# Experts' first products: one float32 product against three float32r products of split operands

## The chip, the core and the metric

The kernel runs on one core of one Trainium2 chip. Its time is the device time of one execution in microseconds. Engines of the core work beside each other and meet at semaphores: TensorE (PE; its weight loads are shown as PEld), VectorE (DVE), ScalarE (ACT), GpSimd (POOL), and SyncE (SP), which here only issues DMAs.

## What is computed

Two layers. The first adds causal attention and a mixture of eight experts to `x`, the second adds relative-position attention with 16 heads and a low-rank mixture, each with a modulated layer norm ahead of it. `x` is 2 x 1024 x 128, all in float32. The change is in the experts of the first layer:

```python
N = B * T                              # 2048 rows
C = ceil(1.5 * N / E)                  # 384 slots for each of E = 8 experts
buf = zeros(E, C, D).at[chosen_e, pos_c].add(x_flat * kept)        # D = 128
h = gelu(einsum('ecd,edf->ecf', buf, w1) + b1[:, None, :])         # F = 512
eo = einsum('ecf,efd->ecd', h, w2) + b2[:, None, :]
y = eo[chosen_e, pos_c] * (chosen_p * kept)[:, None]
```

## The kernel before

Each engine has its own program, written out by hand; their order is the order of the code, and every dependence is a wait on a named semaphore, `ev("...")`. Nothing else schedules the work. The stages follow each other: first attention (to about 78 us of the span), router and scatter, experts (from 108 to 154 us), gather, then the second attention in 128 slots of about 5.6 us, and the low-rank mixture at the end.

**Ahead of the experts.** GpSimd writes each of the 2048 rows to its slot in memory with 16 indirect DMAs (`scatter`, line 761), eight for each half of the batch, the second eight once the second half's numbers are known (`slot_places`, line 1174). When all have landed SyncE loads the slots of the eight experts back, one DMA each (line 666). In that time TensorE computes the second layer's modulation and bias vectors (lines 1631, 1471, 1478) and fills its time with products of the identity (`keep_clock`, line 1456). ScalarE takes the bias vectors out of PSUM (`vec_out`, line 939) and the modulation (`mod_out`, line 883). SyncE stores the bias vectors in memory (line 662) and later loads strips of them. `w1` (128 x 8 x 512) has lain in SBUF since the start.

**The experts.** For expert e, TensorE turns its three tiles of 128 slots into PSUM (`turn_slots`, line 1664, in the bank CX or MI). VectorE copies them to `slotT` (`slots_out_of_bank`, line 1288). TensorE multiplies: four products of 128 x 384, one for each quarter of the 512 hidden columns, into four PSUM half banks `four_sc` (line 1679). ScalarE applies Gelu to each quarter (line 959) and writes it to `gelu`, which has two buffers in the tile `probsT`. TensorE then runs the second products, 12 of 128 x 128 into `PT` (line 1690), and VectorE adds `b2` (line 1296). The order on TensorE is a round for each e: first products of e, transposes of e + 2, second products of e - 1. Each of the four first products waits only for the Gelu of the same quarter of the expert before. SyncE stores each expert's rows, and when all are stored GpSimd gathers them.

**Names.** `E` = 8, `FC` = 4 quarters, `CAP` = 384, `CT` = 3. The tile regions are shared over time: `first` and `qk0` are the same memory, so are `probsT` (with its view `tmp`) and `qk1`, and `rows_mod` and `masked`. `rows0` is a view of `first`; `mask0` one of `raw_qk`. `passes` is `((0, 0), (1, 0), (0, 1))`: high by high, low by high, high by low, the three products that the last stage already uses on split operands (lines 1745 and 1774). `link` makes the next instruction of the same engine wait for this one. Semaphores of the change's surroundings: `pv0` counts the first attention's context products, `h_turned` the transposes of normed rows, `hidden_full` the first products, `expert_full` the second ones, `slots_turned` and `slotT_ready` the slots' way from PSUM.

## Time and profile before

| | us |
|---|---|
| runs, median of 3 | 940.33 |
| lowest and highest | 938.63, 941.22 |
| the profiled execution's own time | 938.76 |
| its span, first to last instruction | 937.0 |
| TensorE busy | 897.0 |
| VectorE, ScalarE, GpSimd busy | 582.7, 642.7, 306.6 |
| mean granted TensorE clock, share of full | 0.98 |

The page names groups of instructions by line, engine and operation, with the tile written before the arrow and those read behind it. A float32 product stands as two records on TensorE, a transpose and a float32r or bf16 product as one. The timeline merges instructions of a group that follow each other without a gap: its time runs from the first start to the last end, so that groups overlap a little; start to start is the better measure of what a block takes. Ends of matmuls are modelled. In the chain of waits each piece is what released the next.

### The profile page before, as it was taken

To read this page: it belongs to the slowest core of one execution; us is meant where nothing else is said; L and a number is where in the kernel's file an instruction comes from. 1 tells how busy PE (TensorE), PEld (TensorE's weight loads), DVE (VectorE), ACT (ScalarE), POOL (GpSimd) and SP (SyncE) were. 2 spreads that over 40 slices of the span, in tenths; PEclk is the share of its full clock that TensorE was granted. 3 is DMA by queue.
4 is the path that set the end of the run, shared out by engine and by line. 5 is a ranking of instruction groups with operands and counts; after the bars stand their busy time and mean duration, and the time that the engine had idled before them with its cause. 6 is when DMAs were issued, how large, how long until landed. Compare 5 with 4: busy or idle time off the path is not lost.

```text
span 937.0 us, 25427 instructions
## 1 busy us (share of the span) xinstructions
PE 897.0 (96%) x10209; PEld 661.7 (71%) x10209; DVE 582.7 (62%) x1352; ACT 642.7 (69%) x1094; POOL 306.6 (33%) x393
## 2 busy tenths in 40 slices
PE   7999995699999999999999999999999999999988
PEld 5687784376677777767777777767677777776777
DVE  6557112685656666666666666666666666667895
ACT  4552332487887877878878788787887887877343
POOL 4233802543333234241423223232414232225220
PEclk8998898799999999999999999999999999999999
DMA  8400532100020002002000200110020002000001
GB/s 241 162 2 23 171 127 57 32 1 2 2 94 2 3 17 79 2 2 94 2 3 1 94 2 2 50 46 2 2 95 1 2 2 41 3 2 2 1 12 34
DMA packets 27128, 35.48 MB, mean 38 GB/s; under 512 B 6042, under 2 KB 21716, under 8 KB 26836
## 3 DMA queue, kind: packets, MB, share of 16 engines
q1 hardware_dynamic: 25988, 31.76, 10.5%
q0 software_dynamic: 1024, 2.10, 0.8%
q8 instruction: 82, 1.34, 0.6%
q14 instruction: 34, 0.28, 0.1%
HBM read 28.48 MB, written 5.37 MB: 36 GB/s over the span
## 4 chain that ended last, share of the span: by engine, by line
PE 88%; DVE 6%; issue 2%; DMA 1%; ACT 1%; POOL 1%; SPq 0%; DVEq 0%; ACTq 0%; POOLq 0%
PE CX L448 24%; PE SC L411 19%; PE PT L431 15%; PE MI L392 6%; PE MI L390 3%; PE CX L467 3%; PE PT L1690 2%; PE SC L1679 2%; PE SC L1774 2%; PE SC L1540 1%; PE CX L1788 1%; PE SC L1456 1%; PE MI L467 1%; PE PT L1550 1%; PE MI L1563 1%
## 5 line engine op out<-in xcount | busy, mean ns | idle before, releaser
L570 DVE CUSTOM_DVE_ANT_0 soft<-SC,strips 128x1024 f32<-128x1024 f32 x256 | 303.3, 1222 | 76.7 <-PE SC L411 76.7
L531 ACT ACTIVATE soft<-soft,nmax 128x1024 f32<-128x1024 f32 x256 | 294.2, 1150 | 1.8 <-DVE nmax L570 1.8
L448 PE MATMUL CX<-PTs,V 128*64 128x256 f32 x2048 | 244.7, 381 | 0.0
L516 ACT COPY PTs<-PT 128x1024 f32<-128x1024 f32 x128 | 129.6, 1013 | 134.7 <-PE PT L431 134.7
L411 PE MATMUL SC<-qk 64*128 64x512 f32 x1536 | 209.6, 404 | 3.2 <-DVE nmax L570 1.5
L448 PEld LDWEIGHTS CX<-PTs,V 128*64 128x64 f32 x2048 | 142.8, 137 | 92.8 <-issue 35.2
L431 PEld LDWEIGHTS PT<-ident,soft 64*128 64x128 f32 x4096 | 158.5, 138 | 68.0 <-issue 28.6
L578 DVE COPY PTs<-PT 128x512 f32<-128x512 f32 x128 | 88.6, 692 | 159.8 <-PE PT L431 159.8
L431 PE MATMUL PT<-ident,soft 64*128 64x64 f32 x4096 | 175.6, 225 | 2.7 <-ACT PTs L516 2.4
L411 PEld LDWEIGHTS SC<-qk 64*128 64x128 f32 x1536 | 135.8, 186 | 27.3 <-issue 1.7
L617 POOL TENSOR_TENSOR x<-x,wo_out 128x256 f32<-128x256 f32 x64 | 47.4, 741 | 205.3 <-DVE wo_out L587 205.3
L358 POOL CAST qk<-raw_qk 128x512 fp32r<-128x512 f32 x60 | 36.8, 613 | 237.1 <-ACT raw_qk L334 237.1
L360 POOL TENSOR_TENSOR qk<-raw_qk,qk 128x512 fp32r<-128x512 f32 x60 | 77.8, 1296 | 4.8
L523 ACT COPY PTs<-PT 128x512 f32<-128x512 f32 x128 | 74.1, 579 | 0.3 <-PE PT L431 0.2
L392 PE MATMUL MI<-hT,wpair 128*64 128x512 f32 x244 | 65.7, 617 | 0.0
L531 ACT ACTIVATION_READ_ACCUMULATOR soft<-soft,nmax 128x1 f32 x256 | 49.4, 193 | 0.0
L620 POOL TENSOR_TENSOR x<-x,wo_out 128x256 f32<-128x256 f32 x64 | 46.8, 732 | 5.0
L467 PE MATMUL CX<-wog,ctxs 64*128 64x128 f32 x256 | 42.4, 286 | 0.1
L467 PE MATMUL MI<-wog,ctxs 64*128 64x128 f32 x256 | 42.4, 286 | 0.0
L959 ACT ACTIVATE probsT<-SC,cols 128x384 f32<-128x384 f32 x32 | 18.6, 582 | 29.6 <-PE SC L1679 28.1
L1017 ACT ACTIVATE probsT<-SC,cols 128x512 f32<-128x512 f32 x32 | 21.9, 691 | 20.4 <-PE SC L1774 20.4
L334 ACT ACTIVATE raw_qk<-MI 128x512 f32<-128x512 f32 x60 | 35.2, 586 | 0.3 <-PE MI L392 0.3
(281 smaller groups left out, 991.3 us busy)
## 6 DMA issues: line engine op xcount, KB each, us to landing
strips<-bias_vec SPq DMA_DIRECT2D x8, 1920.0 KB, 8.7
arena<-in_L_ffn_w SPq DMA_DIRECT2D x1, 2048.0 KB, 12.5
slots_in<-arena SPq DMA_DIRECT2D x1, 1536.0 KB, 9.6
arena<-slots_in SPq DMA_DIRECT2D x8, 192.0 KB, 4.0
slots_out<-arena SPq DMA_DIRECT2D x8, 192.0 KB, 2.0
x<-in_L_attn_x SPq DMA_DIRECT2D x2, 512.0 KB, 4.4
out<-x SPq DMA_DIRECT2D x4, 256.0 KB, 2.3
arena<-in_L_wmod SPq DMA_DIRECT2D x2, 384.0 KB, 5.7
```

What stands on the lines that cost most here:

```text
L360: pool.tensor_tensor(qk[u % 2][:, k + 1, at], raw_qk[:, c % 2, :], qk[u % 2][:, k, at].bitcast(F32), ALU.subtract).then_inc(ev("low_out"), 1)
L392: ins = pe.matmul(bank[mine, :], wpair[:, p % 2, "qk".index(kind), mine], rhs, start=True, stop=True)
L411: ins = pe.matmul(SC[hd][:, k * CK:(k + 1) * CK], qk[u % 2][mine, qp, i * P:(i + 1) * P], qk[u % 2][mine, kp, k * CK:(k + 1) * CK], start= ...
L431: ins = pe.transpose(PT[r][:, t * DK:(t + 1) * DK], soft[mine, n % RING, hd, t * P:(t + 1) * P], ident[mine, mine])
L448: ins = pe.matmul(CX[hd * DK:(hd + 1) * DK, 0:2 * P], V1[:, vb, t, hd * DK:(hd + 1) * DK], PTs[:, g % 2, hd, t, :], start=(t == 0), stop=( ...
L467: ins = pe.matmul(dst, ctxs[mine, g % 4, t * P:(t + 1) * P], wog[mine, u % B, u // B, :], start=(hd == 1 or (g == GROUPS - 1 and t == 0)), ...
L516: act.copy(turned_out(n, 0), turned_in(0)).then_inc(ev("ptA_out"), 1)
L523: act.copy(turned_out(n, 1)[:, 1, :, :], PT[1][:, :].rearrange("p (t q) -> p t q", t=TB)).then_inc(ev("ptB_half"), 1)
L531: act.activation(soft[:, n % RING, hd, :], soft[:, n % RING, hd, :], ACT.Exp, bias=nmax[:, j:j + 1], scale=-1.0, accum_out=rsum[:, hd, n % ...
L570: dve.tensor_tensor_reduce(soft[:, n % RING, hd, :], SC[hd][:, :], strips[:, u // B % 2, hd, i * P:i * P + S], 1.0, 3.4e38, ALU.add, ALU.m ...
L578: dve.tensor_copy(turned_out(n, 1)[:, 0, :, :], PT[0][:, :].rearrange("p (t q) -> p t q", t=TB)).then_inc(ev("ptB_out"), 1)
L617: pool.tensor_tensor(x[:, t0:t0 + 2, :], x[:, t0:t0 + 2, :], wo_out[:, g % 2, 1, :, :], ALU.add).then_inc(ev("x_half"), 1)
```

## The change

- `w1` is split once: ScalarE casts each expert's part to float32r (`w1_split[0]`, in `qk1`), VectorE subtracts that from the original (`w1_split[1]`, in `qk0`). ScalarE's casts wait for the load of `w1` and for the last context product, which still reads that memory as `tmp`; VectorE's subtractions wait for GpSimd's and TensorE's last reads of `rows0` and for the casts.
- The turned slots are split too: a rounded copy and a subtraction into `masked`, two buffers, in the place of the copy to `slotT`. From the third expert on this waits for the first products of two experts back.
- Each first product becomes three float32r products that accumulate in PSUM. TensorE waits for the split of `w1` where it waited for its load.
- `gelu` moves from `probsT` to `hT` and `probs`; the gates' scratch moves to `raw_qk`.
- VectorE no longer waits there for the store of the bias vectors.

```diff
--- before.py
+++ after.py
@@ -133,7 +133,6 @@
 
         w1 = part(arena, 0, E * F).rearrange("p (e f) -> p e f", e=E)
         w2 = part(arena, 4096, E * F).rearrange("p (e c d) -> p e c d", e=E, c=FC)
-        slotT = part(arena, 8192, E * CAP)
         slot_rows = part(arena, 11264, E * CAP).rearrange("p (t d) -> p t d", t=E * CT)
         wmod = [part(arena, 14336, 768), part(arena, 15104, 768)]
         siluT = part(arena, 15872, 4)
@@ -163,6 +162,8 @@
         gbb = part(flat, 27 * P, E)
         h_ffn = [qk0[:, 0:2, :].rearrange("p a n -> p (a n)"), qk0[:, 2:4, :].rearrange("p a n -> p (a n)")]
 
+        w1_split = [w[:, :, :].rearrange("p a (h f) -> p (a h) f", f=F) for w in (qk1, qk0)]
+
         passes = ((0, 0), (1, 0), (0, 1))
 
         hot_wide = part(flat, 0, 8 * P).rearrange("p (j t d) -> p j t d", j=2, t=4)
@@ -172,7 +173,8 @@
         rows0 = first[:, 0:2, :].rearrange("p a (t d) -> p (a t) d", d=D)
         exps0 = (probs[:, 0, :], probs[:, 1, :], first[:, 2, :], first[:, 3, :])
         mask0 = raw_qk[:, :, :].rearrange("p a n -> p (a n)")
-        gelu = tmp[:, 0:24, :].rearrange("p (a c t) q -> p a c (t q)", a=2, c=FC)
+        gelu = [w[:, 0:FC * CAP].rearrange("p (c n) -> p c n", c=FC) for w in (hT, probs[:, :, :].rearrange("p a n -> p (a n)"))]
+        gate_scratch = mask0.rearrange("p (t d) -> p t d", d=D)
         act_r = tmp.rearrange("p (a c t) q -> p a c (t q)", a=2, c=FC)
         b2b = V1[:, 0, :, :]
         rt = V1[:, 1, 1:7, :].rearrange("p a (t e) -> p a t e", e=E)
@@ -776,17 +778,18 @@
             pool.wait_ge(ev("h_ready"), 6)
             link(pool.tensor_tensor(rows_mod[:, tiles(0), :], rows0[:, tiles(0), :], bc_tiles(mod[:, 0, 0, 2, :], TB), ALU.mult))
             link(pool.tensor_tensor(rows_mod[:, tiles(0), :], rows_mod[:, tiles(0), :], bc_tiles(mod[:, 0, 0, 1, :], TB), ALU.add))
+            pool.sem_inc(ev("rows_read"), 1)
             pool.wait_ge(ev("slots_zeroed"), 16)
             scatter(0)
             pool.wait_ge(ev("rows_mod_ready"), 1)
             scatter(1)
 
             pool.wait_ge(ev("mod_copied"), 4)
-            gate(1, 0, tmp[:, 24:30, :])
+            gate(1, 0, gate_scratch)
             pool.wait_ge(ev("ld_wo"), 16)
             for b in range(B):
                 pool.tensor_tensor(wog[:, b, :, :], woall[:, :, :], bc_tiles(mod[:, 1, b, 0, :], PAIRS), ALU.mult).then_inc(ev("wog_ready"), 1)
-            gate(1, 3, tmp[:, 24:30, :])
+            gate(1, 3, gate_scratch)
             pool.sem_inc(ev("mod1_ready"), 1)
 
             pool.wait_ge(ev("slots_stored"), 16 * E)
@@ -948,6 +951,10 @@
             norm_out(1, (1,))
             exp_logits0(0)
             exp_logits0(1)
+            act.wait_ge(ev("ld_w1"), 16)
+            act.wait_ge(ev("pv0"), NT)
+            for e in range(E):
+                act.copy(w1_split[0][:, e, :], w1[:, e, :]).then_inc(ev("w1_high"), 1)
             vec_out(2)
             vec_out(3)
             mod_out(1)
@@ -956,7 +963,7 @@
                     act.wait_ge(ev("hidden_full"), e * FC + c + 1)
                     if e >= 2:
                         act.wait_ge(ev("expert_full"), e - 1)
-                    act.activation(gelu[:, e % 2, c, 0:CAP], four_sc[c][:, 0:CAP], ACT.Gelu,
+                    act.activation(gelu[e % 2][:, c, 0:CAP], four_sc[c][:, 0:CAP], ACT.Gelu,
                                    bias=cols[:, e * FC + c:e * FC + c + 1]).then_inc(ev("gelu_out"), 1)
             for k in range(2):
                 act.wait_ge(ev("var_quarter"), k + 1)
@@ -1230,7 +1237,11 @@
             for b in range(B):
                 slot_weights(b)
             mod_columns(1)
-            dve.wait_ge(ev("vec_stored"), 16)
+            dve.wait_ge(ev("rows_read"), 1)
+            dve.wait_ge(ev("h_turned"), 8)
+            for e in range(E):
+                dve.wait_ge(ev("w1_high"), e + 1)
+                tt(w1_split[1][:, e, :], w1[:, e, :], w1_split[0][:, e, :].bitcast(F32), ALU.subtract).then_inc(ev("w1_low"), 1)
             dve.wait_ge(ev("ld_b2"), 16)
 
             def norm_scaled(some):
@@ -1284,8 +1295,13 @@
 
             def slots_out_of_bank(e):
 
+                bank = (CX, MI)[e % 2][:, 0:CAP]
                 dve.wait_ge(ev("slots_turned"), e + 1)
-                dve.tensor_copy(slotT[:, e * CAP:(e + 1) * CAP], (CX, MI)[e % 2][:, 0:CAP]).then_inc(ev("slotT_ready"), 1)
+                if e >= 2:
+                    dve.wait_ge(ev("hidden_full"), FC * (e - 1))
+                dve.tensor_copy(masked[:, e % 2, 0, 0:CAP], bank).then_inc(ev("slot_high"), 1)
+                dve.wait_ge(ev("slot_high"), e + 1)
+                tt(masked[:, e % 2, 1, 0:CAP], bank, masked[:, e % 2, 0, 0:CAP].bitcast(F32), ALU.subtract).then_inc(ev("slotT_ready"), 1)
 
             for e in range(2):
                 slots_out_of_bank(e)
@@ -1666,7 +1682,7 @@
 
             turn_slots(0)
             turn_slots(1)
-            pe.wait_ge(ev("ld_w1"), 16)
+            pe.wait_ge(ev("w1_low"), E)
             pe.wait_ge(ev("ld_w2"), 16)
             pe.wait_ge(ev("mod_copied"), 4)
             pe.wait_ge(ev("vec_ready"), 4)
@@ -1676,8 +1692,10 @@
                     for c in range(FC):
                         if e >= 1:
                             pe.wait_ge(ev("gelu_out"), (e - 1) * FC + c + 1)
-                        mm(four_sc[c][:, 0:CAP], w1[:, e, c * P:(c + 1) * P], slotT[:, e * CAP:(e + 1) * CAP],
-                           start=True, stop=True).then_inc(ev("hidden_full"), 1)
+                        for m, (wp, hp) in enumerate(passes):
+                            ins = mm(four_sc[c][:, 0:CAP], w1_split[wp][:, e, c * P:(c + 1) * P], masked[:, e % 2, hp, 0:CAP],
+                                     start=(m == 0), stop=(m == 2))
+                        ins.then_inc(ev("hidden_full"), 1)
                     if e + 2 < E:
                         turn_slots(e + 2)
                 if e >= 1:
@@ -1687,7 +1705,7 @@
                         pe.wait_ge(ev("expert_out"), d - 1)
                     for t in range(CT):
                         for c in range(FC):
-                            ins = mm(PT[d % 2][:, t * P:(t + 1) * P], gelu[:, d % 2, c, t * P:(t + 1) * P], w2[:, d, c, :],
+                            ins = mm(PT[d % 2][:, t * P:(t + 1) * P], gelu[d % 2][:, c, t * P:(t + 1) * P], w2[:, d, c, :],
                                      start=(c == 0), stop=(c == FC - 1))
                     ins.then_inc(ev("expert_full"), 1)
             pe.wait_ge(ev("gelu_out"), E * FC)
```

On ScalarE the casts stand between the router's exponentials (944, now 947) and the second pair of bias vectors (939, now 942). Before, from the last bias vector of the first pair on:

```order
L939 ACTIVATE arena<-SC 16x512 [waits s_vec_full]
L875 ACTIVATE hT<-SC,modc 128x512 [waits s_h_turned] x2
L944 ACTIVATE V<-V 128x64 [waits s_logits_shifted] x2
L939 ACTIVATE arena<-PT 16x512 [waits s_vec_full]
L939 ACTIVATE arena<-SC 16x512 [waits s_vec_full]
L883 COPY mod<-SC 128x512 [waits s_mod_full] x2
L959 ACT_TABLE_LOAD
```

The same place on ScalarE in the changed kernel:

```order
L942 ACTIVATE arena<-SC 16x512 [waits s_vec_full]
L878 ACTIVATE hT<-SC,modc 128x512 [waits s_h_turned] x2
L947 ACTIVATE V<-V 128x64 [waits s_logits_shifted] x2
L957 CAST qk<-arena 128x512 [waits s_pv0,s_ld_w1]
L957 CAST qk<-arena 128x512 x7
L942 ACTIVATE arena<-PT 16x512 [waits s_vec_full]
L942 ACTIVATE arena<-SC 16x512 [waits s_vec_full]
L886 COPY mod<-SC 128x512 [waits s_mod_full] x2
L966 ACT_TABLE_LOAD
```

What moved: two bias vectors, the two copies of the modulation and the table load for Gelu now stand behind eight casts.

On VectorE the place is the start of the expert stage (arena here is `slotT`, later the output rows). Before:

```order
L1097 TENSOR_SCALAR modc<-MI 128x2x2
L1288 COPY arena<-CX 128x384 [waits s_slots_turned,s_ld_b2,s_vec_stored]
L1288 COPY arena<-MI 128x384 [waits s_slots_turned]
L1288 COPY arena<-CX 128x384 [waits s_slots_turned]
L1296 TENSOR_TENSOR arena<-PT,V 128x384 [waits s_expert_full]
L1288 COPY arena<-MI 128x384 [waits s_slots_turned]
```

VectorE in the changed kernel, from the same instruction on:

```order
L1104 TENSOR_SCALAR modc<-MI 128x2x2
L1244 TENSOR_TENSOR qk<-arena,qk 128x512 [waits s_w1_high,s_h_turned,s_rows_read]
L1244 TENSOR_TENSOR qk<-arena,qk 128x512 [waits s_w1_high] x7
L1302 CAST masked<-CX 128x384 [waits s_slots_turned,s_ld_b2]
L1304 TENSOR_TENSOR masked<-CX,masked 128x384 [waits s_slot_high]
L1302 CAST masked<-MI 128x384 [waits s_slots_turned]
L1304 TENSOR_TENSOR masked<-MI,masked 128x384 [waits s_slot_high]
L1302 CAST masked<-CX 128x384 [waits s_hidden_full,s_slots_turned]
L1304 TENSOR_TENSOR masked<-CX,masked 128x384 [waits s_slot_high]
L1312 TENSOR_TENSOR arena<-PT,V 128x384 [waits s_expert_full]
```

What moved: eight subtractions stand ahead of the first slots, and each expert's slots take a second instruction, which waits for the first.

## Rows read from the trace of the kernel before

**Rows 1.** the page's part 4: shares of the span by engine, along the chain

```profile
PE 88%; DVE 6%; issue 2%; DMA 1%; ACT 1%; POOL 1%; SPq 0%; DVEq 0%; ACTq 0%; POOLq 0%
```

**Rows 2.** the chain in order of time: start us, us, what

```profile
103.29 2.23 DMA slots_in<-rows_mod,arena
...
106.02 3.08 DMA arena<-slots_in
...
118.40 2.58 PE SC L1679 x8
...
154.00 0.57 DVE arena L1296
```

**Rows 3.** TensorE timeline, experts: start us, us, then line, tiles, shapes, count

```profile
98.88 7.73 PE L1456 MATMUL PT<-ident 128*128 128x128 f32 x60
108.31 0.52 PE L1664 MATMUL CX<-ident,arena 128*128 128x128 f32 x3 [1.70 <-DMA arena<-slots_in]
109.14 0.55 PE L1664 MATMUL MI<-ident,arena 128*128 128x128 f32 x3 [0.32 <-DMA arena<-slots_in]
109.67 2.82 PE L1679 MATMUL SC<-arena 128*128 128x384 f32 x8
112.32 0.49 PE L1664 MATMUL CX<-ident,arena 128*128 128x128 f32 x3
...
115.56 2.84 PE L1690 MATMUL PT<-arena,probsT 128*128 128x128 f32 x24
118.24 2.75 PE L1679 MATMUL SC<-arena 128*128 128x384 f32 x8
```

**Rows 4.** timeline of TensorE, late float32r products of 512 columns

```profile
921.07 3.00 PE L1745 MATMUL SC<-qk,w_parts 128*128 128x512 f32 x12
923.91 5.63 PE L1774 MATMUL SC<-masked,w_parts 128*128 128x512 f32 x24
929.38 0.61 PE L1788 MATMUL CX<-woall,probsT 128*128 128x128 f32 x4
```

**Rows 5.** timeline of VectorE, ahead of the stage and in it

```profile
83.94 1.23 DVE L1226 TENSOR_TENSOR rows_mod<-first,mod 128x1024 f32<-128x1024 f32 x1
...
95.65 0.15 DVE L1097 TENSOR_SCALAR modc<-MI 128x4 f32<-128x4 f32 x1
108.96 0.56 DVE L1288 COPY arena<-CX 128x384 f32<-128x384 f32 x1 [13.16 <-PE CX L1664]
...
118.44 0.56 DVE L1296 TENSOR_TENSOR arena<-PT,V 128x384 f32<-128x384 f32 x1 [5.03 <-PE PT L1690]
```

**Rows 6.** timeline of ScalarE, ahead of the stage and in it

```profile
90.51 0.26 ACT L944 ACTIVATE V<-V 128x64 f32<-128x64 f32 x1 [2.68 <-DVEq L1154]
...
97.42 0.59 ACT L883 COPY mod<-SC 128x512 f32<-128x512 f32 x1 [3.01 <-PE SC L1478]
...
110.59 2.52 ACT L959 ACTIVATE probsT<-SC,cols 128x384 f32<-128x384 f32 x4 [9.58 <-PE SC L1679]
```

**Rows 7.** groups of ScalarE by line and shape: count, busy us, mean ns

```profile
L1008 ACT CAST lowrank<-MI 128x512 fp32r<-128x512 f32 x4 | 2.3, 586 | 10.5 <-PE MI L1754 10.5
...
L903 ACT ACTIVATE first<-first,nmax 128x512 f32<-128x512 f32 x1 | 0.7, 721 | 1.6 <-DVE nmax L1114 1.6
```

**Rows 8.** DMA issues: tiles, queue, count, KB each, median us to landing

```profile
bias_vec<-arena SPq DMA_DIRECT2D x1, 128.0 KB, 2.7
```

**Rows 9.** lines 1383, 761 (min/median/max ns), GpSimd timeline at 899

```profile
L1383 DVE TENSOR_TENSOR probsT<-probsT x16: 677/691/1753, 881.9 to 930.3; 128x512 f32<-128x512 f32 x16
...
L761 POOL DMA_INDIRECT slots_in<-rows_mod,arena x16: 958/958/1242, 78.5 to 103.3; - x16
...
899.02 1.59 POOL L824 TENSOR_TENSOR qk<-hT,qk 128x512 fp32r<-128x512 f32 x1
```

**Rows 10.** line 1456 in two stretches: length, busy us (count), granted clock

```profile
77.00:83.50 6.50, 4.79 (x22) 4.80 (x23) 0.50 0.09 30
101.00:106.60 5.60, 5.60 (x51) 5.42 (x49) 1.00 0.14 47
```

## What I predict, before the changed kernel has run

> **What bounds the kernel now.** I read the page first: the chain that ended last is TensorE for 88% of the span [rows 1]. The edit sits in the expert stage, so next I read the chain in order of time there. It reaches the stage through the scatter's last landing (103.29 + 2.23 us) and the load of the slots (106.02 + 3.08 us), stays on TensorE for every product, and leaves at 154.00 with the last output addition [rows 2]. The reader should see two things. A microsecond taken from the products there is a microsecond of the kernel, since all that follows hangs on that last addition. And work on ScalarE and VectorE that ends before about 108.3 us, when the first slots are turned [rows 3], is hidden by the scatter, which is GpSimd's and the DMA's.
>
> In the stage TensorE repeats one round: a block of first products (line 1679), three transposes (1664), twelve second products (1690). A block takes 2.58 us [rows 2]; it is four float32 products recorded as eight, 0.3225 us a record. The second products of one expert run from 115.56 to 118.24, 24 records at 0.1117 us [rows 3]. So a float32 record costs (0.3225 - 0.1117)/256 = 0.00082 us a column and 0.006 us on top.
>
> **Part 1: the products.** Removed: 4 float32 products of 384 columns per expert, 2.58 us. Added: 12 float32r products of 384 columns. The trace has float32r only at 512 columns: 24 of them start at 923.91 and the next line starts at 929.38, 0.2279 us each, one record per product; the 12 of line 1745 take 2.84 us (921.07 to 923.91), which is 12 x 0.2279 and 0.10 left over for the change from float32 [rows 4]. A float32r product is one record where float32 has two, and I take half of the float32 slope for it, 0.00041 us a column, which leaves 0.2279 - 512 x 0.00041 = 0.018 fixed and gives 384 x 0.00041 + 0.018 = 0.175; scaling the whole with the columns would give 0.171. I take **0.175 us**, the dearer of two close readings. The block becomes 12 x 0.175 + 0.10 = 2.20 us, 0.38 less than 2.58. The bounds: 0.1645 if the fixed part is float32's (0.158 + 0.006), with no cost for the change of type, gives 1.97; 0.2279, if it does not shrink with the columns at all, gives 2.83.
>
> The Trainium skill's page "FP8 and Floating Point Precision", section TensorE Precision Notes, counts true FP32 as four passes through the array and the reduced kind as a shortened read; by that count three products cost three quarters, 1.94 us a block, and the saving would be 0.64. The float32 rows agree with four passes (0.645 us a product against 4 x 384/2.4 = 640 ns), the float32r rows run 7% over one pass (0.2279 against 213 ns), and the sum goes by the rows.
>
> **Part 2: the split of the slots.** VectorE copied the turned slots of an expert in one instruction, 0.56 us (108.96) [rows 5]. Now it is a rounded copy and a subtraction that waits for it; a 384-wide two-input operation out of PSUM takes 0.56 us too (118.44). For the first expert nothing covers the second one. The copy ends at 109.52 and TensorE started the products at 109.67 [rows 3], 0.15 later; now the subtraction ends near 110.10 and the products start at 110.25, **0.58 us later**. This is the only new exposed wait. The first block itself took 2.65 us (109.67 to 112.32); now about 2.27, so it ends at 112.52, 0.20 later than before. From the second expert on the pair is hidden: VectorE does it right after the output addition of an earlier expert, and TensorE wants it a round later, 4.9 us or more; 0.56 + 0.56 + 0.56 us fit. Queued behind it on VectorE is only the next output addition, which the products read two rounds on. The new wait on the products that last read the buffer (two experts back) is met by then.
>
> Does the Gelu become the bound? Four take 2.52 us (110.59) [rows 6]; a round is 2.20 + 3 x 0.11 (the transposes) + 2.68 = 5.2 us. Even without second products between (experts 0 and 1) the fourth Gelu of expert 0 ends near 113.7, and the product that waits for it starts near 114.5. No.
>
> **Part 3: the split of w1.** ScalarE makes 8 casts of 512 columns, placed after the last router exponential (90.51 + 0.26) and ahead of two vector copies and the two copies of the modulation (97.42) [rows 6]. A cast from SBUF to float32r is not in the trace; a 512-wide cast out of PSUM takes 0.586, an exponential from SBUF 0.721 [rows 7]. I take 0.62, nearer to the first since it has no accumulator: 5.0 us, done at 95.8 (95.5 to 96.5). The two vector copies at 0.59 follow, to 97.0 (97.7 at most), so the modulation copy is late by 0.3 us at worst, and TensorE asks for it at 109.6. Behind the vector copies hangs SyncE's store of the bias vectors, 2.7 us to landing [rows 8]: done by 100.5, and SyncE goes on only when the scatter has landed, 105.5. VectorE's 8 subtractions (512 wide, both inputs in SBUF, 0.69 us median [rows 9]) start after 95.80 [rows 5] and end at 101.3, with 8 us to spare before TensorE waits for them; only if every one took the slowest row's 1.75 us would they end at 109.8 and the split of the first slots start 0.85 late. I cost them at nothing; the scatter covers them. The dropped wait for the bias store, the moved scratch of the gates, the flag that the rows were read and the activations' new places cost nothing: same instructions, same counts.
>
> **Sum.** Against the profiled execution (938.76 us, span 937.0): seven blocks save 7 x 0.38 = 2.66, the first expert loses 0.20, together **-2.5 us**, all on the chain, so 936.3 for it. That execution lies 1.6 under the median of the runs (940.33), and the same difference is taken from the median: **937.8 us**. A measurement of this kernel tells about 0.3%, 2.8 us, from no change: the forecast is a gain that just fails to count.
>
> **Rivals.**
> - *The fixed part of float32r goes away at 384 columns.* For it: float32 has only 0.006 us on top. Against: all the float32r blocks of the trace show 0.228. Blocks of 1.97 save 7 x 0.61, the first ends even: -4.3, **936.0 us**.
> - *The clock falls at the stage's start.* TensorE's filler ends at 106.61, then there are two short groups of transposes, and the products now start 0.58 later [rows 3]. The granted clock was 0.50 (1.2 GHz) from 77.0 to 83.5; a record of the filler there took 4.79/22 = 0.218 us against 5.60/51 = 0.110 at 1.00 [rows 10]; that fall came after a stretch of small products. Against: before, the clock stayed at 1.00 through a gap nearly as long. If it falls for the same 6.6 us, half of it, 3.3, is lost: **941.1 us**.
> - *A float32r product doesn't shrink with its columns*, because something per product (its weight load) sets the 0.228. Against: float32 second products follow each other at 0.112 with the same load. Blocks of 2.83 lose 0.25 each, and the first 0.8: +2.6, **942.9 us**.
> - *Slower: the subtractions of w1 hold up the scatter.* They run from 95.8 to 101.3, in the middle of the second half of the scatter, which is on the chain. For it: line 1383, an addition with both inputs in SBUF, takes 0.677 alone and up to 1.753 while GpSimd computes, and GpSimd's own line 824 took 1.59 at that moment [rows 9]. Against: lines 1226 and 1227 have two SBUF inputs as well (83.94 on, 1.23 us [rows 5]), and the scatters issued beside them took the same 0.958 as all the others [rows 9]. If GpSimd stood still for all eight, the slots would come 8 x 0.69 = 5.5 us later: **943.3 us**; the kernel is slower than before once more than 2.5 us of it is lost.
>  The Trainium skill, "SBUF — State Buffer", section Who interferes with whom, has this as a rule: a VectorE instruction with two SBUF inputs and a GpSimd operation that reads SBUF exclude each other for a whole instruction. The rows of lines 1383 and 824 agree, those of 1226 and the scatter do not.
> - *The change doesn't do what it says*, the products still run in two records: line 1745 has one record per float32r product, so I leave it no chance worth a number.
>
> **How the numbers follow.** Forecast 0.58 (its own range 937.0 to 938.6), fixed part gone 0.13, clock 0.13, no shrinking 0.04, scatter 0.06, anything else 0.06. The line for faster is 937.5: the cheap rival and some 0.22 of the forecast's own spread lie below it, 0.36 with a little of the rest. Slower needs 943.2: the scatter rival and a third of the rest, 0.08. Within 0.3% 0.56. The range runs from 935.6 to 941.3: it takes in the forecast, the cheap rival and the clock.
>
> **What would show it.** Right: blocks of first products start to start 2.1 to 2.3 us with 12 records at 0.17 to 0.18; the first at about 1.9 us after the first transposes, where it was 1.36; the round 5.2 instead of 5.6 (2.58 + 0.33 + 2.68); the chain still on TensorE from 109 to 151; ScalarE's casts over by 96.5 and VectorE's subtractions by 102; scatter issues at 0.958. Wrong: records at 0.163 or 0.228, scatter issues that stretch, a granted clock under 1.00 between 108 and 118, waits for Gelu or for the slots in the middle of the stage.

## The result, and the profile after

| | before | changed |
|---|---|---|
| median of 20 runs each, us | 938.62 | 936.00 |
| lowest and highest | 937.08, 941.22 | 934.59, 939.96 |
| ratio, with its 95% interval | | 0.9976 (0.9967 to 0.9986) |
| the profiled execution | 938.76 | 938.53 |
| its span | 937.0 | 936.8 |

The change takes 0.24% off, 2.3 us by the ratio, 2.6 by the medians: less than the 0.3% that counts, though the interval lies wholly below 1. The profiled execution of the changed kernel is among its longest (five of the twenty took 938.5 us or more), so it shows what eats the gain.

TensorE's timeline in the stage, changed kernel; it answers to [rows 3] (1680 the transposes, 1696 the first products, 1708 the second ones):

```profile
100.98 6.95 PE L1472 MATMUL PT<-ident 128*128 128x128 f32 x60
109.36 0.52 PE L1680 MATMUL CX<-ident,arena 128*128 128x128 f32 x3 [1.43 <-DMA arena<-slots_in]
109.87 0.55 PE L1680 MATMUL MI<-ident,arena 128*128 128x128 f32 x3
111.28 3.88 PE L1696 MATMUL SC<-masked,qk 128*128 128x384 f32 x12 [0.86 <-DVE masked L1304]
...
117.75 2.84 PE L1708 MATMUL PT<-arena,hT 128*128 128x128 f32 x24
120.35 2.34 PE L1696 MATMUL SC<-masked,qk 128*128 128x384 f32 x12
122.53 0.49 PE L1680 MATMUL CX<-ident,arena 128*128 128x128 f32 x3
122.86 2.84 PE L1708 MATMUL PT<-arena,probs 128*128 128x128 f32 x24
125.46 2.34 PE L1696 MATMUL SC<-masked,qk 128*128 128x384 f32 x12
```

Read it in three places. A settled round goes from 120.35 to 125.46, 5.11 us: the block of twelve products takes 2.18, the second products 2.60. Before, that was 2.58 and 2.68 (115.56 to 118.24), a round of 5.59. So a round saves 0.48. But the first block stands at 3.88 instead of 2.34, and the first transposes start at 109.36 instead of 108.31.

The chain of waits in order of time tells where the second came from:

```profile
94.27 0.95 POOL slots_in L763
...
98.06 1.32 POOL slots_in L763
99.38 0.30 issue
99.68 1.50 POOL slots_in L763
101.18 0.31 issue
101.48 1.50 POOL slots_in L763
102.98 0.30 issue
103.29 0.96 POOL slots_in L763
```

Before, the sixteen issues of the scatter took 0.958 at the median, and all of the second half did. Here three take 1.32, 1.50 and 1.50, together 1.45 more. In VectorE's timeline the subtractions of w1 ran at just that time, and the split of the slots follows:

```profile
97.85 4.91 DVE L1244 TENSOR_TENSOR qk<-arena,qk 128x512 fp32r<-128x512 f32 x8
109.98 0.56 DVE L1302 CAST masked<-CX 128x384 fp32r<-128x384 f32 x1 [7.23 <-PE CX L1680]
110.58 0.56 DVE L1304 TENSOR_TENSOR masked<-CX,masked 128x384 fp32r<-128x384 f32 x1
```

The windows view shows what the first block met (busy us of each engine, then the granted clock, DMA share, GB/s): a granted clock of 0.50, which is 1.2 GHz, where it was 1.00 in the kernel before. First changed, then before:

```profile
111.40:114.80 3.40, 3.40 (x11) 3.40 (x12) 0.76 (x2) 1.53 (x3) 3.40 (x2) 0.50 1.03 270
```

```profile
109.30:115.00 5.70, 5.70 (x22) 3.48 (x22) 1.34 (x3) 3.70 (x7) 5.70 (x4) 1.00 1.06 336
```

The page's part 4 has POOL at 2% of the chain where [rows 1] had 1%, and TensorE at 87%.

### The profile page after: what moved, and what is told of

It reads as the page before. It is cut to its first block, busy times and chain, and to the rows that moved or that the text cites. A ratio compares the mean times of both kernels' runs of the same rounds, so it can differ in the third digit from the quotient of the medians.

```text
span 936.8 us, 25524 instructions
## 1 busy us (share of the span) xinstructions
PE 897.6 (96%) x10241; PEld 668.6 (71%) x10241; DVE 592.0 (63%) x1368; ACT 645.7 (69%) x1102; POOL 308.1 (33%) x393
## 3 DMA queue, kind: packets, MB, share of 16 engines
q0 software_dynamic: 1024, 2.10, 0.7%
## 4 chain that ended last, share of the span: by engine, by line
PE 87%; DVE 6%; POOL 2%; issue 2%; DMA 1%; ACT 1%; SPq 0%; DVEq 0%; ACTq 0%; POOLq 0%
PE CX L450 24%; PE SC L413 19%; PE PT L433 15%; PE MI L394 6%; PE MI L392 3%; PE CX L469 3%; PE PT L1708 2%; PE SC L1696 2%; PE SC L1792 2%; PE SC L1556 1%; PE CX L1806 1%; PE SC L1472 1%; POOL probsT L799 1%; POOL slots_in L763 1%; PE PT L1566 1%
## 5 line engine op out<-in xcount | busy, mean ns | idle before, releaser
L469 PEld LDWEIGHTS CX<-wog,ctxs 64*128 64x128 f32 x256 | 33.9, 190 | 0.8 <-issue 0.7
```

What stands on the lines that cost most here:

```text
L469: ins = pe.matmul(dst, ctxs[mine, g % 4, t * P:(t + 1) * P], wog[mine, u % B, u // B, :], start=(hd == 1 or (g == GROUPS - 1 and t == 0)), ...
```

## One measure for all the runs

A run's time also holds what the clock does elsewhere. In the executions that were profiled the second half of the scatter starts (ninth issue) at 94.3 to 94.8 us when the clock was 0.50 from about 77 to 84, and at 91.3 to 92.2 when it stayed up there: 3 us that no edit here touches. (In e3_after_scatter and g1_one_input it was down for the half of that time, and the ninth issue came at 92.8 and 92.7; f2_early_late, at 93.4, delays it by its own edit.) So the stage is measured from that ninth issue, in five lengths, all from the timelines: to the start of the sixteenth issue; to the first transposes; from there to the first products; from there to the end of the last output addition; and, of TensorE, from the filler's end to the first products. The last column is what follows the stage, to the end of the span.

| profiled execution | 16th issue | transposes | to products | rest | filler to products | behind the stage |
|---|---|---|---|---|---|---|
| before | 8.85 | 13.87 | 1.36 | 44.89 | 3.1 | 782.4 |
| changed | 10.28 | 15.08 | 1.92 | 42.59, fell | 3.4 | 782.9 |
| e1_split_alone | 9.20 | 13.99 | 1.39 | 44.83 | 1.6 | 783.4 |
| e2_one_product | 9.18 | 14.10 | 1.92 | 30.83 | 2.3 | 783.5 |
| e3_after_scatter | 10.35 | 15.42 | 1.92 | 43.39, fell | 4.8 | 781.7 |
| e4_forms | 10.78 | 16.25 | 1.92 | 42.58, fell | 4.0 | 783.5 |
| g1_one_input | 9.09 | 14.12 | 1.92 | 42.43, fell | 3.5 | 782.9 |
| f2_early_late | 8.83 | 13.81 | 1.92 | 40.92 | 2.0 | 783.5 |
| e6_high_first | 9.66 | 14.48 | 1.33 | 41.12 | 1.6 | 784.4 |
| e7_clock | 10.28 | 15.43 | 1.89 | 41.04 | | 782.3 |
| f8_three_clock | 8.83 | 15.44 | 1.89 | 41.01 | | 782.4 |
| f9_all | 8.84 | 15.58 | 1.47 | 41.03 | | 783.5 |
| f10_short_fill | 8.84 | 13.80 | 1.33 | 41.10 | | 783.0 |
| f5_before_clock | 8.83 | 15.11 | 1.55 | 44.82 | | 782.3 |

"fell" marks a granted clock of 0.50 in the first blocks. The filler column is empty where filler also stands between the transposes. Behind the stage the length goes with the clock too: it is 781.7 to 782.4 where the granted clock did not fall again after 175 us, 782.9 to 783.0 where it fell once near 190 (changed, g1_one_input, f10_short_fill), 783.4 to 783.5 where it fell once between 896 and 914, and 784.4 where it did both (e6_high_first).

## The experiments

**The split of w1 by itself (e1_split_alone).**

```diff
-dve.tensor_copy(masked[:, e % 2, 0, 0:CAP], bank) ... (and its subtraction)
+dve.tensor_copy(slotT[:, e * CAP:(e + 1) * CAP], (CX, MI)[e % 2][:, 0:CAP]).then_inc(ev("slotT_ready"), 1)
...
-for m, (wp, hp) in enumerate(passes): mm(..., w1_split[wp][...], masked[...])
+mm(four_sc[c][:, 0:CAP], w1[:, e, c * P:(c + 1) * P], slotT[:, e * CAP:(e + 1) * CAP], ...)
```

> The change's split of w1 alone (8 casts on ScalarE, 8 subtractions on VectorE) and all its moved scratch, but the slots are copied once and the first products are the four float32 products of the kernel before. Theory A (the subtractions hold up the scatter): three scatter issues beside them take 1.3 to 1.5 us instead of 0.96, the first slots are turned 1.0 to 1.4 us later than before, the rounds are 5.6 us as before, and the kernel is 1.0 to 1.4 us slower than the kernel before (ratio about 1.0013). Rival B (the split is covered, and the later start came from something else): the scatter's issues stay at 0.96 and the time is that of the kernel before within 0.3 us.

Measured: ratio to before 1.0010 (0.9997 to 1.0023), medians 939.18 against 938.21. In its trace one issue stretched, to 1.31 us, and then the subtractions gave way: single ones took 743 ns where the changed kernel's longest is 693.

```profile
L1245 DVE TENSOR_TENSOR qk<-arena,qk x8: 677/688/743, 98.4 to 102.7; 128x512 fp32r<-128x512 f32 x8
```

The contention is real, its size is not fixed: 0.35 us of issues here, 1.45 in the changed kernel. That isn't due to the edit: e2_one_product, below, whose program is the changed kernel's up to the first products, has one stretched issue of 1.31 and seven of 0.96. By the time alone A and B are not told apart, since the interval (0.3 us less to 2.2 more) holds both; the trace speaks for A with the smaller price.

**One product of three (e2_one_product).** The other two are left out.

```diff
-for m, (wp, hp) in enumerate(passes): mm(..., w1_split[wp][...], masked[:, e % 2, hp, 0:CAP], start=(m == 0), stop=(m == 2))
+mm(..., w1_split[0][...], masked[:, e % 2, 0, 0:CAP], start=True, stop=True)
```

> Only the product of the two high parts is made, so two thirds of the first products are left out, and the output is less exact; the splits stay. Theory A (TensorE is the chain and a float32r product of 384 columns costs 0.1746 us): a block is 4 products in 0.70 us and a round falls from 5.11 to 5.11 - 8 x 0.1746 = 3.71 us, so the kernel is 8 x 1.40 = 11.2 us faster than the changed kernel, some 13.4 faster than the kernel before. Rival B (part of a round is another engine's: four Gelus take 2.5 us, two slot operations and an output addition 1.7 us): TensorE waits inside the round, the round stays at or over 4.1 us and the gain over the changed kernel is under 8 us.

Measured: ratio 0.9859 (0.9841 to 0.9877), 925.58 against 938.21, 12.6 us. Its round:

```profile
116.15 0.95 PE L1695 MATMUL SC<-masked,qk 128*128 128x384 f32 x4
116.94 0.49 PE L1680 MATMUL CX<-ident,arena 128*128 128x128 f32 x3
117.26 2.84 PE L1706 MATMUL PT<-arena,probs 128*128 128x128 f32 x24
119.86 0.95 PE L1695 MATMUL SC<-masked,qk 128*128 128x384 f32 x4
```

3.71 us, to the hundredth what A says, without an idle gap. B falls for a settled round: TensorE is its chain, and a float32r product of 384 columns is worth (5.11 - 3.71)/8 = 0.175 us of it. The gain over the changed kernel was to be 11.2 and is 10.4 by the medians, 11.0 by the ratios. One round shows why it is less: the four products of the second expert, with no second products ahead of them, took 1.60 us instead of 0.79, because three of them waited for Gelu, whose four instructions come only every 0.47 us.

```profile
112.00 0.19 PEld L1695 LDWEIGHTS SC<-masked,qk 128*128 128x128 f32 x1 [0.22 <-ACT hT L966]
112.47 0.19 PEld L1695 LDWEIGHTS SC<-masked,qk 128*128 128x128 f32 x1 [0.28 <-ACT hT L966]
```

**Subtractions behind the scatter (e3_after_scatter).**

```diff
 scatter(1)
+pool.sem_inc(ev("scatter_issued"), 1)
...
+dve.wait_ge(ev("scatter_issued"), 1)
 for e in range(E): (the subtractions)
```

> The changed kernel, with VectorE's eight subtractions of w1 made to wait until GpSimd has issued the whole scatter. Theory A (the subtractions stretch the scatter): all sixteen issues take 0.96 us, the first slots are turned 1.0 to 1.4 us earlier than in the changed kernel; the subtractions (8 x 0.60 = 4.8 us) now begin near 103.5 and end near 108.5, still ahead of the first slots, so the kernel is 1.0 to 1.4 us faster than the changed kernel, if nothing on GpSimd beside them stretches in turn (what it does after the scatter is not on the chain). Rival B (the issues stretch for another reason, the load of the DMA queues for one): the same issues stretch again, and the time is that of the changed kernel within 0.5 us.

Measured: 0.9982 (0.9968 to 0.9996), 937.28, and issues of 1.38, 1.50 and 1.50. This run tests nothing of what it was made for: VectorE started at 95.87, released by GpSimd's queue, while the issues ran to 104.1.

```profile
95.87 4.90 DVE L1246 TENSOR_TENSOR qk<-arena,qk 128x512 fp32r<-128x512 f32 x8 [0.39 <-POOLq L786]
```

The flag stands behind eight issues in the program and went up while the fourth of them was still to start. Here, then, a flag of its own said that the queue had passed, not that the engine had done the work ahead of it.

**Which forms stretch an issue (e4_forms).** The added instructions wait for all casts and stand ahead of the modulation's columns.

```diff
+for e in range(4): tt(hT[...512], w1[:, e, :], w1_split[0][:, e, :].bitcast(F32), ALU.subtract)
+for b in range(2): tt(hT[...1024], w1[...], bc_tiles(mod[:, 0, 1, 2, :], TB), ALU.mult)
```

> A probe: ahead of the work of the split, VectorE makes four subtractions of the same operands with a plain float32 output into another buffer, then two products of 1024 elements with one broadcast operand (the form of the gates' lines, which did not stretch the scatter), and then the eight real subtractions. Nothing is left out, the extra results are overwritten later. Theory A1 (any VectorE operation with two dense SBUF inputs stretches a scatter issue): issues beside the four plain ones are 1.3 to 1.5 us too, those beside the broadcast ones 0.96. Theory A2 (the float32r output is what matters): only the issues beside the real eight stretch. Theory A3 (the place in the scatter matters, not the form): the same issues as in the changed kernel stretch, whichever form runs beside them.

One execution was measured, 937.64 us. GpSimd's timeline there, from the second issue of the half on, and VectorE's at two of them:

```profile
92.96 1.24 POOL L763 DMA_INDIRECT slots_in<-rows_mod,arena  x1 [0.30 <-issue]
94.51 1.14 POOL L763 DMA_INDIRECT slots_in<-rows_mod,arena  x1 [0.30 <-issue]
95.95 1.69 POOL L763 DMA_INDIRECT slots_in<-rows_mod,arena  x1 [0.30 <-issue]
97.95 0.96 POOL L763 DMA_INDIRECT slots_in<-rows_mod,arena  x1 [0.30 <-issue]
```

```profile
94.13 0.69 DVE L1242 TENSOR_TENSOR hT<-arena,qk 128x512 f32<-128x512 f32 x1
```

```profile
95.58 1.23 DVE L1244 TENSOR_TENSOR hT<-arena,mod 128x1024 f32<-128x1024 f32 x1
```

A2 falls (plain float32 outputs stretch too), and so does the part of A1 that spares the broadcast form: it gives the longest issue of all. A3 falls as well: the tenth and eleventh issues of the scatter, 0.96 in the changed kernel, are the first to stretch. What decides is when an issue starts. At 94.51 a subtraction had run since 94.13, 0.38 us; the issue took 0.19 too long, so its work began some 0.57 us after the subtraction's start. At 95.95 the 1024-wide product had run 0.37 us; the issue took 0.73 too long, which is 1.10 after that one's start. Each time the issue stood until the running instruction, less its last tenth of a microsecond, was over. The changed kernel agrees: subtractions 0.602 apart from 97.85 on, an issue at 98.06 that took 0.36 too long, again 0.57 after the start.

When the two start together either can come first. In f8_three_clock, below, subtractions started at 85.33 and the issue of 85.37 stretched, its work again beginning some 0.57 after that start (it is one of the first half's issues, for which nobody waits):

```profile
85.33 1.89 DVE L1239 TENSOR_TENSOR qk<-arena,qk 128x512 fp32r<-128x512 f32 x3
```

```profile
85.37 1.48 POOL L763 DMA_INDIRECT slots_in<-rows_mod,arena  x1 [0.30 <-issue]
```

In f2_early_late one started at 86.10, and the issue of 86.12 took 0.96.

**One input instead of two (g1_one_input).** The low parts of w1 are left out as zero.

```diff
-tt(w1_split[1][:, e, :], w1[:, e, :], w1_split[0][:, e, :].bitcast(F32), ALU.subtract)
+dve.tensor_scalar(w1_split[1][:, e, :], w1[:, e, :], 0.0, None, ALU.mult)
```

> The changed kernel, with VectorE's eight subtractions of w1 replaced by eight instructions of the same size and place with one SBUF input (a product with zero), so the low parts of w1 are left out as zero; TensorE's work is unchanged. Theory A (a scatter issue that begins while VectorE runs an instruction with two SBUF inputs stands until that instruction ends): with one input the issues are all 0.96 us, and the first slots are turned 13.8 us after the ninth scatter issue began, as in the kernel before (94.44 to 108.31 there 13.9, and 15.1 in the changed kernel), so the time is up to 1.4 us under the changed kernel's (934.6 to 935.6). Rival B (any traffic of VectorE beside the scatter, or the w1 reads themselves, stretches it): the issues beside the eight are 1.3 to 1.5 us again and the time is the changed kernel's.

Measured: 0.9973 (0.9958 to 0.9988). Two issues still took 1.08, the others 0.96; the sixteenth started 9.09 after the ninth and the transposes 14.12. The transposes are nearly A's, but one input is not free: the two long issues are the two that began beside the eight. Nor are they B's 1.3 to 1.5 us: this form is quick (418 ns) and over sooner, and held an issue up by 0.12 at most. The time did not follow (935.88; 934.6 to 935.6 expected); in the profiled execution the clock fell in the stage here as well.

**The split moved to idle time, five ahead of the router choice (f2_early_late).**

```diff
 vec_out(1)
+(ScalarE's eight casts, from behind exp_logits0(1))
...
 tt(rows_mod ...).then_inc(ev("rows_mod_ready"), 1)
+w1_low_part(7); w1_low_part(6); (waits for rows_read, h_turned); w1_low_part(0), (1), (2)
 router_choice(1)
...
 slots_out_of_bank(0); slots_out_of_bank(1)
+w1_low_part(3), (4), (5)
```

(TensorE waits for the first five parts ahead of the stage, and for one more ahead of each of experts 3 to 5.)

> The changed kernel with the split of w1 moved out of the scatter's second half: ScalarE's casts stand right after the two vector copies where ScalarE idled (79.4 to 85.6), VectorE makes the low parts of experts 7, 6, 0, 1, 2 ahead of the second router choice (idle from 86.6 to 90.1) and those of experts 3, 4, 5 after the split of the second expert's slots. Nothing is left out. Theory A (contention with the scatter costs 0.4 to 1.4 us on the chain): all eight issues of the second half take 0.96 us, the slots are turned 13.9 us after the first of these issues, and the kernel is 0.4 to 1.4 us faster than the changed kernel (934.6 to 935.6, ratio to the kernel before about 0.9965). Two issues of the first half may stretch instead (nobody waits for these). Rival B (the place of the split doesn't matter to the chain): the time is the changed kernel's, 936.0, or worse, because VectorE's router choice starts late: five times 0.60 us fill 3.0 of its 3.5 us of idle.

Measured: 0.9965 (0.9952 to 0.9978), 935.27. Eight issues of 0.96 in the second half and transposes at 13.81, as A has it; the clock did not fall in the stage. B's second half came true too. VectorE's subtractions and, behind the router choice, TensorE:

```profile
86.10 3.21 DVE L1240 TENSOR_TENSOR qk<-arena,qk 128x512 fp32r<-128x512 f32 x5
```

```profile
90.88 0.39 PE L1618 MATMUL CX<-arena 128*128 128x56 bf16 x7 [2.58 <-DVE arena L1166]
```

The logits were there at 88.0, the subtractions ended at 89.3, and TensorE's wait for the choice grew from 1.38 (in the changed kernel) to 2.58: 1.20 lost ahead of the scatter for 1.3 gained beside it. The idle time held three of them, not five; A had counted on 3.5 us of it, read in an execution with the clock down in that stretch.

**The products start on the rounded slots (e6_high_first).**

```diff
-pe.wait_ge(ev("slotT_ready"), e + 1)
+pe.wait_ge(ev("slot_high"), e + 1)
...
+if c == 0 and m == 2: pe.wait_ge(ev("slotT_ready"), e + 1)
```

> The changed kernel, with one wait moved: TensorE starts an expert's first products when the rounded slots are there and asks for their low part only ahead of the third product of the first block, since the first two products don't read it. Theory A (the exposed part of the slots' split is the prediction's 0.58 us): the first products start 1.3 to 1.4 us after the first transposes where they now start 1.92, and the third product, 0.35 us later, waits some 0.2 us more, so the stage ends about 0.35 to 0.5 us earlier and the kernel takes 935.5 to 935.7. Rival B (the clock is what decides at the stage's start): with the products earlier, TensorE's idle time is shorter, a fall of the clock at the stage's start may go away, and the kernel gains 1.0 to 2.0 us.

Measured: 0.9976 (0.9965 to 0.9988), 936.52. In the trace all of A and B is there: products 1.33 after the transposes, rest 41.12, no fall. The median doesn't show it. In the profiled execution, 934.98 us, 784.4 us follow the stage, 1.5 more than in the changed kernel's: there the clock fell both near 188 and near 906. One trace doesn't say how often it does.

**TensorE kept busy up to the stage (e7_clock).**

```diff
-keep_clock(PT[0], 30)
+keep_clock(PT[0], 37)
...
 turn_slots(0)
+keep_clock(PT[0], 2)
 turn_slots(1)
+keep_clock(PT[0], 2)
```

> The changed kernel with TensorE kept busy up to the stage: 37 instead of 30 filler products ahead of the wait for the slots, and two behind each of the first two groups of transposes. Nothing is left out. Theory A (the idle time between the filler and the first products lets the granted clock fall for 3.4 us in the changed kernel's profiled execution, which costs the first block 3.72 - 2.18 = 1.5 us): the clock stays at 1.00 from 109 to 115, the first block takes 2.2 us, and the median is up to 1.5 us under the changed kernel's 936.0, with fewer executions over 938. Rival B (the fall comes from elsewhere, or sits in one execution in four only): the median moves by less than 0.4 us, or by +0.2 for the filler.

Measured: 0.9962 (0.9950 to 0.9975), 933.83 against 938.32; eight of twelve runs lie between 933.5 and 934.1, under every run of the changed kernel. Its windows view at the stage's start, and the first block:

```profile
109.00:115.00 6.00, 6.00 (x44) 5.93 (x43) 1.63 (x3) 4.31 (x8) 5.92 (x6) 1.00 1.03 319
```

```profile
108.61 2.34 PE L1698 MATMUL SC<-masked,qk 128*128 128x384 f32 x12
```

A in the trace: 2.34 for the block (2.17 to the next line), rest 41.04, 1.55 less than the changed kernel's 42.59. Over the changed kernel it brought 2.2 us by the medians and 1.3 by the ratios, whose intervals overlap: so the size is not settled, and the medians' 2.2 is more than A allows. In its execution the clock also stayed up from 77 to 84, ahead of the edit, and at 190, where the changed kernel's fell again.

**The same filler in the kernel before (f5_before_clock).**

> The kernel before with the same extra filler on TensorE as the run that kept TensorE busy up to the stage (37 instead of 30, and two behind each of the first two groups of transposes); nothing else is changed. Theory A (the fall of the clock at the stage's start belongs to the changed kernel, whose products start 0.58 us later and after a longer idle time): before it did not fall there, so the filler brings nothing: within 0.5 us of the kernel before (938.3). Rival B (in part of its executions the kernel before pays the same fall, and the filler is a gain of its own): 1.0 to 2.2 us faster than the kernel before; then the gain of the changed kernel with filler over this one, 2 to 3 us, is what the change itself is worth when the clock is even.

Measured: 1.0004 (0.9994 to 1.0015). A: filler brings the kernel before nothing. In the trace it costs 1.2 us, transposes at 15.11 instead of 13.87, since 37 products outlast the slots' arrival. The median doesn't show this 1.2 either, and one trace doesn't say why; so the difference between this run and the one above (939.04 to 933.83) is not the price of the change. In the two traces the stretch from the ninth issue to the stage's end takes 61.5 and 58.4 us: with filler in both and no fall in either, the change is worth 3.1 there.

**Three early, five late, with filler (f8_three_clock); then with everything (f9_all).** ScalarE's casts stand as in f2_early_late, the filler as in e7_clock. The eight subtractions: 0 to 2 ahead of the router choice, 3 and 4 behind the first two slots, 5 to 7 one in each of the rounds 1 to 3.

```diff
-w1_low_part(7); w1_low_part(6) ... (0), (1), (2)
+w1_low_part(0), (1), (2)
 router_choice(1)
...
+w1_low_part(3); w1_low_part(4)
 for e in range(E):
+    if 1 <= e < 4: w1_low_part(e + 4)
```

> The changed kernel with the extra filler, and with w1's split moved: ScalarE's casts right after the two vector copies; VectorE's subtractions for experts 0 to 2 ahead of the second router choice, in 2 us of idle time, those of 3 and 4 after the slots of the first two experts, and those of 5 to 7 one in each of three rounds. Nothing is left out. Theory A (subtractions beside the scatter's second half cost 0.4 to 1.4 us of chain, and five ahead of the router choice were two too many, which cost 1.2 us there): eight issues of 0.96 us, router choice as early as in the changed kernel, and a time 0.4 to 1.4 us under the kernel with filler alone (933.8), 932.4 to 933.4. Rival B (the chain absorbs it, or a late subtraction that waits for GpSimd's 2.4 us multiplications holds up a split of slots): 933.8 or more, with a wait of TensorE for the slots or for the low parts of w1 in the trace.

Measured: 0.9957 (0.9945 to 0.9969), 934.01 against 938.97; the best ratio of those that leave nothing out, though its interval overlaps that of filler alone. The time is B's, without the wait that B names. The second half's issues are all 0.96, TensorE's wait for the choice is 1.39 again, no round waits. Yet the transposes did not come earlier (15.44). The next run, with the early products as well, makes it plain:

> As the run before it, and TensorE starts an expert's first products when the rounded slots are there, and waits for their low part only ahead of the third product. Theory A (with the clock even, the exposed 0.58 us of the slots' split is on the chain): another 0.3 to 0.5 us off, 932.0 to 933.0. Rival B (it is given back at the next wait, for the slots of the second expert or Gelu): the same time as the run before it within 0.2 us.

Measured: 0.9969 (0.9958 to 0.9980), 935.69, which neither theory has: it was to be 0.3 to 0.5 under the run before it, or the same, and is 1.7 over it. In the traces the stage from the ninth issue on is 0.3 shorter, but that issue comes 0.8 later, and 1.2 more follow the stage, where the clock fell near 906. Transposes at 15.58, products 1.47 later; here TensorE is late by its own filler, with no idle time before the transposes:

```profile
98.83 9.12 PE L1481 MATMUL PT<-ident 128*128 128x128 f32 x74
107.78 0.49 PE L1689 MATMUL CX<-ident,arena 128*128 128x128 f32 x3
```

**Filler cut back to its old length (f10_short_fill).** The rest is as in f9_all.

```diff
-keep_clock(PT[0], 37)
+keep_clock(PT[0], 30)
 turn_slots(0)
-keep_clock(PT[0], 2)
+keep_clock(PT[0], 1)
```

(The same behind the second group.)

> The run with everything moved (w1's split out of the scatter's second half, first products on the rounded slots), but with the filler ahead of the wait for the slots back at 30 products, and one instead of two behind each of the first two groups of transposes. Nothing is left out. In the run with 37 the last issue came 8.84 us after the first of the second half, as it should, and yet the slots were turned 15.6 us after it, where the kernel before needs 13.9: the 37 filler products ran to 107.7 and TensorE itself was late. Theory A (the filler took back what the scatter gained): transposes 13.8 to 14.0 us after the first of the eight issues, first products 1.4 us later, the rest of the stage 41.0 us if the clock does not fall in it, so 56.3 us from that issue to the stage's end instead of 58.1; the time is 1.0 to 1.8 us under that run, 933.9 to 934.7. Rival B (with the short filler the clock falls again at the stage's start): the rest of the stage takes 42.5 us and the time is that of the run with 37 within 0.5 us (935.2 to 936.2).

Measured: 0.9962 (0.9949 to 0.9975), 935.45 against 938.58. The trace has A to a tenth: 13.80, 1.33, 41.10, sum 56.23 against 60.12 before and 59.59 in the changed kernel. The time is not A's but in B's range, without B's mechanism: this execution had the clock at 0.50 from 77.8 to 84.6 and its ninth issue at 94.76, 3.4 us later than in f8_three_clock, and 0.7 more behind the stage. The shortest stage did not give the shortest run.

## Why the prediction came out as it did

- **The bound.** TensorE's chain held: 87%, no idle gap in a settled round, and the run with one product of three gave its 1.40 us in a settled round in full. Right.
- **The product.** Forecast 0.175 us from half the float32 slope; measured 0.1746, start to start in the middle of a block. The block was to be 2.20 and is 2.18. The fixed part did not go away (the rival's 1.97 a block), nor did the product stay at 0.228 (its rival's 2.83).
 The four-pass count of the Trainium skill, "FP8 and Floating Point Precision", section TensorE Precision Notes, gives an estimate of 1.94 a block, 0.161 a product. The trace has 0.1746, and 0.08 on top for the block.
- **The step that failed in the sum's first half: "0.10 for the change of type".** It was charged to the block, and the second products were left at 2.68. The block has little more than its twelve records (12 x 0.1746 = 2.10, and 0.08 between), and the second products, which are followed by float32r now, take 2.60. So a round saves 0.40 and 0.08, 0.48, not 0.38; with the first block the stage's rest shrank by 44.89 - 41.04 = 3.85 where nothing fell. This was a price read off one place and used at one end of the block only.
- **The split of the first slots.** 1.92 after the transposes against 1.36: 0.56 later, 0.58 forecast. Right.
- **ScalarE's casts** took 0.53 us each, not 0.62 (90.88, eight in 4.24). Nothing hung on it: done at 95.1, bias vectors stored in time.
- **The step that failed in the sum's second half: "I cost them at nothing; the scatter covers them".** The subtractions ran 2 us later than forecast (in the profiled execution TensorE was at 1.2 GHz from 90.9 to 101.1, where before it was from 93.9 to 100.7, so the products ahead of the modulation's columns took longer), still inside the scatter, and did what the rival said: the sixteenth issue started 1.43 later and the transposes 1.21. The rival was given 0.06 and up to 5.5 us; in its mechanism it was right, in its price it was not, since an issue waited only for what was left of one instruction (e4_forms). The counter-argument was wrong. Lines 1226 and 1227 have two SBUF inputs and stretched nothing, but only because of when they ran: line 1226 started at 83.94, an issue at 83.84, the next ones at 85.11 and 86.37, each time with the instruction of that moment not yet begun, or its first 1.10 us over. The same form in the middle of an issue's start made it 1.69.
 The Trainium skill, "SBUF — State Buffer", section Who interferes with whom, says that the side that comes second is blocked for the whole of the other's instruction, and that VectorE's two-port modes contend as well as two SBUF inputs. These traces agree with the first where VectorE came first: the issue's work began 0.57 and 1.10 us after the start of 512- and 1024-wide instructions, some 0.12 us before their recorded end. They don't where the issue came first: in e1_split_alone a subtraction grew to 743 ns at most beside issues of 0.96 us, from 688 at the median, and there the measurement decides. The issue of 1.08 us beside the one-input form fits the second.
- **Gelu** never became the bound in the changed kernel: right. It did once where two products were left out, for 0.8 us at the second expert, and not in that run's settled rounds of 3.71.
- **The clock.** A rival at 0.13, costed at 3.3 us for a fall of 6.6. In the profiled execution it fell for 3.4 us and cost 42.59 - 41.04 = 1.55; in e3_after_scatter for 6.8 us and 2.35. Argued against it was that the gap ahead of the products was nearly as long before. Among the profiled executions without filler between the transposes it fell in exactly the four with the longest time between the filler and the first products (3.4 to 4.8 us, against 1.6 to 3.1), and the late scatter and the longer split both lengthen it. That the gap is the cause is supported by the filler run, but the step from 3.1 to 3.4 is small, and one trace of each kernel does not settle how often it falls.
- **The sum.** Forecast -2.5, measured -2.3 by the ratio. The time itself was forecast at 937.8 and is 936.0, under the forecast's own 937.0 to 938.6: it was counted from the median of three runs, 940.33, and twenty give 938.62, which is 1.7 of the 1.8 missed; the wide range held it. In the parts: -3.85 (rounds and first block), +0.56 (split of the slots), and for the scatter +0.12 to +1.21: -3.2 to -2.1, without a fall. In the profiled execution -0.17 (ninth issue), +1.21, +0.56 and -2.30 (with the fall) make -0.70 at the stage's end, and 0.5 of it is lost behind the stage, where the clock fell once more. The number came out right in part by luck: two terms were wrong in opposite directions (too little saved in a round, no loss at the scatter), and a rival holds in part of the executions. The median 936.0 is also the time given for the rival "fixed part gone", whose mechanism the trace excludes.

Open: what makes the clock fall from 77 to 84 in some executions and not in others, with the program identical up to there. It is worth 3 us, more than the change. With the later falls near 190 and 906 it probably is why medians of five to twelve runs could not rank the last versions, whose stages differ by 2 us in the traces; that is argued from one trace of each, and not shown.

## What to carry to other kernels

Work moved "under" a transfer is free only if it doesn't hold up the engine that issues the transfer: VectorE beside GpSimd's indirect DMAs cost up to 0.54 us an issue in the changed kernel, and a row that shows no stretch beside the same form shows only that the two did not meet. When filler or cover is tuned to an arrival, each edit that shifts the arrival needs it tuned again, in both directions. And measure a stage from a mark inside the execution; the total may carry more noise than the edit is worth.

## What was not expected of the hardware

- An issue of GpSimd and VectorE's subtractions fall into one of two patterns, by a few hundredths of a microsecond: issues of 1.50 and each subtraction 0.68 (changed kernel), or issues of 0.96 and some subtractions of 0.74 (e1_split_alone, e2_one_product). The same program can do either: e2_one_product and the changed kernel are alike up to there. One pattern costs the chain 0.54 us an issue and the other nothing.
- GpSimd's queue ran ahead of its engine over several indirect DMAs, so a flag set behind them was up by 95.87, some 8 us before the last issue ended (104.1).
- A float32 block followed by float32r is 0.08 us shorter than one followed by float32.
